# Earlier and longer TensorE warm-up, and a new order of the steps in a two-layer attention and expert kernel

### What does this kernel compute?

```python
# layer 0: norms ahead of each block
q = _ln(latents, sa_ln_g, sa_ln_b)
x = latents + _mha(q, q, sa_in_w, sa_in_b, sa_out_w, sa_out_b)
qc = _ln(x, ca_q_ln_g, ca_q_ln_b)
kv = _ln(tokens, ca_kv_ln_g, ca_kv_ln_b)
x = x + _mha(qc, kv, ca_in_w, ca_in_b, ca_out_w, ca_out_b)
return _fuse_moe(x, moe_ln_g, moe_ln_b, router_w, router_b, fc1_w, fc1_b, fc2_w, fc2_b)
...
# layer 1: norms behind each block, causal self-attention
x = _layernorm(x + _attn(x, x, x, sa_wq, sa_bq, sa_wk, sa_bk, sa_wv, sa_bv, sa_wo, sa_bo, True), ln1_g, ln1_b)
x = _layernorm(x + _attn(x, encoder_output, encoder_output, ca_wq, ca_bq, ca_wk, ca_bk, ca_wv, ca_bv, ca_wo, ca_bo, False), ln2_g, ln2_b)
x = _layernorm(x + _moe(x, router_w, router_b, e_w1, e_b1, e_w2, e_b2), ln3_g, ln3_b)
```

### What was edited?

TensorE waits for the first signal of `ident_ready` (the identity itself) and not for the second (VectorE's rounded copy `ident_r`), runs 32 products and not 20, and then waits for the second. The list is arranged anew; the first lines and the stretches around the norms of the two-tile halves (`caq`, `moe`) are shown. A step kind `fill` is defined and does not occur in the list. The amount of work of each other kind is unchanged.

```diff
-WARM_UP = 20
+WARM_UP = 32
...
 ORDER = """
-    norma sa; turn ctx1; normb sa; normc sa; norma ctx; normb ctx; turn sa; qproj 0 1 0; normc ctx; kproj 0 0 0;
-    kproj 0 0 1; turn ctx; qproj 0 0 0; qproj 0 0 1; ckproj 0; kproj 0 1 0; qproj 0 1 1; max 0 0 0; kproj 0 1 1;
-    max 0 0 0; vproj 0; max 0 0 0 *8; mt 0 0 0; max 0 0 0 *2; unit 0 0 0; max 0 0 1; max 0 0 0; max 0 0 1;
...
-    wsplit; max 0 1 1; oproj 0 0; max 0 1 1; unit 0 1 0; max 0 1 1; norma caq 0; resid 1 0; normb caq 0; max 0 1 1;
...
-    oproj 0 1; norma caq 1; normb caq 1; unit 1 0 0 *2; unit 1 0 1; normc caq 1; unit 1 0 1; av 1 0 0; oev 1 0 0;
-    turn caq 1; otr 1 0 0; qproj 1 1 0; qproj 1 1 1; av 1 0 1; max 1 1 0; oev 1 0 1; otr 1 0 1; max 1 1 0 *2;
-    aturn 1 0; qzero; max 1 1 0; max 1 1 1 *2; wsplit; max 1 1 1; mt 1 1 0; oproj 1 0; max 1 1 1; unit 1 1 0;
-    norma moe 0; mt 1 1 1; normb moe 0; normc moe 0; unit 1 1 0; unit 1 1 1 *2; resid 1 1; av 1 1 0; wsplit *2;
-    oev 1 1 0; turn moe 0; av 1 1 1; otr 1 1 0; oev 1 1 1; otr 1 1 1; fc1 0 0; wsplit; aturn 1 1; route 0 0;
...
+    norma ctx; norma sa; normb sa; normc sa; turn sa; resid 0 0; normb ctx; normc ctx; qproj 0 1 1; kproj 0 0 0;
+    turn ctx; qproj 0 0 0; kproj 0 0 1; qproj 0 0 1; qproj 0 1 0; kproj 0 1 0; vproj 0; ckproj 0; kproj 0 1 1;
+    max 0 0 0 *3; turn ctx1; max 0 0 0 *5; max 0 0 1; mt 0 0 0; max 0 0 0; max 0 0 1; unit 0 0 0; max 0 0 0 *2;
...
+    aturn 0 0; unit 0 1 0; max 0 1 1 *2; wsplit; unit 0 1 0; max 0 1 1; oproj 0 0; unit 0 1 0; norma caq 0;
+    unit 0 1 0; mt 0 1 1; av 0 1 0 *2; unit 0 1 1; normb caq 0; normc caq 0; max 0 1 1 *3; unit 0 1 1; av 0 1 0;
...
+    max 1 0 1; otr 0 1 0; wsplit; max 1 0 0; av 0 1 1; max 1 0 1; oev 0 1 1; max 1 0 0; otr 0 1 1; resid 1 0;
+    mt 1 0 1; aturn 0 1; mt 1 0 0; oproj 0 1; unit 1 0 0; norma caq 1; unit 1 0 0; unit 1 0 1; av 1 0 0;
+    normb caq 1; normc caq 1; oev 1 0 0; turn caq 1; otr 1 0 0; unit 1 0 1; qproj 1 1 0; qproj 1 1 1; av 1 0 1;
+    oev 1 0 1; max 1 1 0 *4; otr 1 0 1; max 1 1 1; mt 1 1 0; aturn 1 0; max 1 1 1; wsplit; max 1 1 1; oproj 1 0;
+    max 1 1 1; unit 1 1 0; norma moe 0; mt 1 1 1; normb moe 0; unit 1 1 0; wsplit; qzero; unit 1 1 1 *2; wsplit;
+    av 1 1 0; oev 1 1 0; normc moe 0; turn moe 0; av 1 1 1; oev 1 1 1; otr 1 1 0; otr 1 1 1; wsplit; fc1 0 0;
+    route 0 0; fc1 0 0; wsplit; aturn 1 1; fc1 0 0; rgate 0 0; fc2 0 0; resid 1 1; oproj 1 1; fc1 0 0 *2;
...
-            pe.wait_ge(ident_ready, 2)
+            pe.wait_ge(ident_ready, 1)
             for _ in range(WARM_UP):
                 pe.matmul(ps_o[:, 0:128], ident[:, :], ident[:, :], start=True, stop=True)
+            pe.wait_ge(ident_ready, 2)
```

More of the change, by code:

```diff
@@ L90 @@
 RING_KINDS = ("kproj", "qproj", "ckproj", "vproj", "cvproj", "mt", "otr", "aturn", "oproj", "turn", "route", "gturn",
-              "gbias", "max", "fc2")
-COUNTED = ("max", "mt", "unit", "av", "fc1", "fc2", "wsplit", "wload")
+              "gbias", "max", "fc2", "fill")
+COUNTED = ("fill", "max", "mt", "unit", "av", "fc1", "fc2", "wsplit", "wload")
 ORDER = """
-    norma sa; turn ctx1; normb sa; normc sa; norma ctx; normb ctx; turn sa; qproj 0 1 0; normc ctx; kproj 0 0 0;
-    kproj 0 0 1; turn ctx; qproj 0 0 0; qproj 0 0 1; ckproj 0; kproj 0 1 0; qproj 0 1 1; max 0 0 0; kproj 0 1 1;
-    max 0 0 0; vproj 0; max 0 0 0 *8; mt 0 0 0; max 0 0 0 *2; unit 0 0 0; max 0 0 1; max 0 0 0; max 0 0 1;
[L98 to L105, removed]
-    wsplit; max 0 1 1; oproj 0 0; max 0 1 1; unit 0 1 0; max 0 1 1; norma caq 0; resid 1 0; normb caq 0; max 0 1 1;
[L107 to L110, removed]
-    oproj 0 1; norma caq 1; normb caq 1; unit 1 0 0 *2; unit 1 0 1; normc caq 1; unit 1 0 1; av 1 0 0; oev 1 0 0;
-    turn caq 1; otr 1 0 0; qproj 1 1 0; qproj 1 1 1; av 1 0 1; max 1 1 0; oev 1 0 1; otr 1 0 1; max 1 1 0 *2;
-    aturn 1 0; qzero; max 1 1 0; max 1 1 1 *2; wsplit; max 1 1 1; mt 1 1 0; oproj 1 0; max 1 1 1; unit 1 1 0;
-    norma moe 0; mt 1 1 1; normb moe 0; normc moe 0; unit 1 1 0; unit 1 1 1 *2; resid 1 1; av 1 1 0; wsplit *2;
-    oev 1 1 0; turn moe 0; av 1 1 1; otr 1 1 0; oev 1 1 1; otr 1 1 1; fc1 0 0; wsplit; aturn 1 1; route 0 0;
[L116 to L130, removed]
@@ new lines @@
+    norma ctx; norma sa; normb sa; normc sa; turn sa; resid 0 0; normb ctx; normc ctx; qproj 0 1 1; kproj 0 0 0;
+    turn ctx; qproj 0 0 0; kproj 0 0 1; qproj 0 0 1; qproj 0 1 0; kproj 0 1 0; vproj 0; ckproj 0; kproj 0 1 1;
+    max 0 0 0 *3; turn ctx1; max 0 0 0 *5; max 0 0 1; mt 0 0 0; max 0 0 0; max 0 0 1; unit 0 0 0; max 0 0 0 *2;
+    unit 0 0 0; max 0 0 0; max 0 0 1; maskr; unit 0 0 0; max 0 0 0 *2; unit 0 0 0; max 0 0 1; max 0 0 0; av 0 0 0;
+    max 0 0 1; max 0 0 0; max 0 0 1; av 0 0 0; mt 0 0 0; resid 0 1; max 0 1 0; max 0 0 1; wsplit; unit 0 0 0;
@@ new lines @@
+    max 0 0 1; unit 0 0 0; max 0 1 0; max 0 0 1; max 0 1 0; unit 0 0 0; max 0 1 0; av 0 0 0; mt 0 0 1; max 0 1 0;
+    max 0 0 1; unit 0 0 0; unit 0 0 1; max 0 0 1 *2; max 0 1 0; av 0 0 0; max 0 1 0; max 0 0 1 *2; oev 0 0 0;
+    unit 0 0 1 *2; max 0 0 1 *2; max 0 1 0; unit 0 0 1; max 0 1 0; av 0 0 1; mt 0 0 1; max 0 1 1; max 0 1 0;
+    av 0 0 1; max 0 1 1; mt 0 1 0; unit 0 0 1; max 0 1 0; unit 0 0 1; max 0 1 0 *2; max 0 1 1; unit 0 1 0;
+    max 0 1 1; av 0 0 1; unit 0 0 1; max 0 1 0; unit 0 0 1; max 0 1 0; max 0 1 1; max 0 1 0; unit 0 1 0; max 0 1 1;
@@ new lines @@
+    av 0 0 1; max 0 1 1; mt 0 1 0; oev 0 0 1; unit 0 1 0; otr 0 0 1; unit 0 1 0; otr 0 0 0; max 0 1 1; av 0 1 0;
+    aturn 0 0; unit 0 1 0; max 0 1 1 *2; wsplit; unit 0 1 0; max 0 1 1; oproj 0 0; unit 0 1 0; norma caq 0;
+    unit 0 1 0; mt 0 1 1; av 0 1 0 *2; unit 0 1 1; normb caq 0; normc caq 0; max 0 1 1 *3; unit 0 1 1; av 0 1 0;
+    turn caq 0; unit 0 1 1; oev 0 1 0; max 0 1 1 *2; qproj 1 0 1; unit 0 1 1; mt 0 1 1; av 0 1 1; qproj 1 0 0;
+    max 1 0 1; unit 0 1 1 *2; av 0 1 1; cvproj 0; max 1 0 0; unit 0 1 1; max 1 0 1; unit 0 1 1; max 1 0 0; av 0 1 1;
@@ new lines @@
+    av 1 1 0; oev 1 1 0; normc moe 0; turn moe 0; av 1 1 1; oev 1 1 1; otr 1 1 0; otr 1 1 1; wsplit; fc1 0 0;
+    route 0 0; fc1 0 0; wsplit; aturn 1 1; fc1 0 0; rgate 0 0; fc2 0 0; resid 1 1; oproj 1 1; fc1 0 0 *2;
+    norma moe 1; normb moe 1; normc moe 1; fc2 0 0; fc1 0 0 *2; fc2 0 0; gturn 0 0; fc1 0 0; fc2 0 0; turn moe 1;
+    fc2 0 0 *2; route 0 1; fc2 0 0; rgate 0 1; fc1 0 1; watt 2; gbias 0 0; fc2 0 0; fc1 0 1; turn x1 0; fc1 0 1;
+    fc2 0 1; qproj 2 0 0; wload; kproj 2 1 0; qproj 2 0 1; fc1 0 1; gturn 0 1; fc1 0 1; kproj 2 0 0; fc2 0 1 *2;
@@ new lines @@
+    watt 3; max 2 0 0 *2; fc1 0 1; max 2 0 1; max 2 0 0; max 2 0 1; fc1 0 1; max 2 0 0; max 2 0 1; fc1 0 1;
+    max 2 0 0; fc2 0 1; max 2 0 0; fc2 0 1; wload; max 2 0 1; fc2 0 1 *2; max 2 0 1; fc2 0 1; gbias 0 1; max 2 0 1;
+    max 2 0 0; turn x1 1; max 2 0 1; resid 2 0; max 2 0 1; max 2 0 0; wload; kproj 2 0 1; wload; kproj 2 1 1;
+    max 2 0 0 *2; wload; max 2 0 0; wload; max 2 0 0 *5; max 2 0 1; mcols 2 0 0; max 2 0 1 *3; mt 2 0 0; max 2 0 1;
+    vproj 2; max 2 0 1; unit 2 0 0; max 2 0 1 *2; wload; unit 2 0 0; mcols 2 0 1; unit 2 0 0; mt 2 0 1; av 2 0 0;
@@ new lines @@
+    unit 2 0 0; unit 2 0 1 *2; av 2 0 0; oev 2 0 0; unit 2 0 1 *2; otr 2 0 0; ckproj 1; av 2 0 1 *2; oev 2 0 1;
+    otr 2 0 1; aturn 2 0; oproj 2 0; norma ln1; normb ln1; normc ln1; turn ln1; qproj 3 0 0; qproj 3 0 1;
+    max 3 0 0 *2; max 3 0 1 *2; mt 3 0 0; mt 3 0 1; unit 3 0 0 *2; cvproj 1; unit 3 0 1; wload; unit 3 0 1;
+    resid 3 0; av 3 0 0; oev 3 0 0; av 3 0 1; oev 3 0 1; otr 3 0 0; otr 3 0 1; aturn 3 0; oproj 3 0; norma ln2;
+    normb ln2; normc ln2; resid 4 0; turn ln2; route 1 0; rsoft 1 0; fc1 1 0 *4; rgate 1 0; fc2 1 0 *2; fc1 1 0;
@@ L131 @@
+    fc2 1 0; fc1 1 0; fc2 1 0; gturn 1 0; fc1 1 0; fc2 1 0; fc1 1 0; gbias 1 0; fc2 1 0 *3; norma ln3; normb ln3;
+    final
 """
@@ L764, in _ @@
                     ins.then_inc(bank_written, 1)
+                elif s[0] == "fill":
+                    pe.matmul(bank[:, 0:128], ident_r[:, :], ident_r[:, :], start=True, stop=True).then_inc(bank_written, 1)
+                    for i in range(1, 4):
+                        ins = pe.matmul(bank[:, i * 128:(i + 1) * 128], ident_r[:, :], ident_r[:, :],
+                                        start=True, stop=True)
+                    ins.then_inc(signals(s)[1], 1)
                 elif s[0] == "route":
```

### Where does the old version spend its time?

The page is one execution under the profiler, slowest core; times in us unless marked ns, Lnnn a source line. Parts: engine busy times, 40 slices in busy tenths (PEclk is TensorE's granted clock), DMA queues, the critical chain, the costliest instruction groups (busy, mean ns, idle before and its releaser), DMA issues.

```text
span 255.1 us, 4655 instructions; the slowest of 8 cores (249.9 to 255.1 us)
## 1 busy us (share of the span) xinstructions
PE 217.3 (85%) x1691; PEld 176.8 (69%) x1691; DVE 158.6 (62%) x500; ACT 138.0 (54%) x249; POOL 38.1 (15%) x64
## 2 busy tenths in 40 slices
PE   2977899999999975999999999999888845847991
PEld 2965385667768554476999998899687633626991
DVE  7647989999885694683543537744597244445235
ACT  8578034656669462347986566334325733305960
POOL 7004475000010550004001000000000052001000
PEclk9999859999999997579999999999979995555997
DMA  6913666100000025000000624225000000000000
GB/s 153 296 46 86 159 173 200 47 1 3 0 3 0 3 94 175 0 0 3 3 3 3 178 94 158 85 85 164 0 1 3 3 0 0 0 3 1 0 4 10
DMA packets 7391, 14.28 MB, mean 56 GB/s; under 512 B 883, under 2 KB 1736, under 8 KB 7368
## 3 DMA queue, kind: packets, MB, share of 16 engines
q1 hardware_dynamic: 7368, 13.97, 18.5%
HBM read 12.86 MB, written 0.07 MB: 51 GB/s over the span
## 4 chain that ended last, share of the span: by engine, by line
PE 67%; DVE 19%; issue 6%; ACT 5%; DMA 1%; SPq 1%; POOL 0%; DVEq 0%; POOLq 0%; ACTq 0%
PE ps_ring L826 13%; PE ps_o L741 8%; PE ps_sc L711 7%; PE ps_ring L645 7%; PE ps_ring L604 4%; PE ps_o L566 3%; PE ps_sc L811 3%; PE ps_sc L813 3%; PE ps_sc L812 3%; DVE k_m L907 2%; PE ps_sc L815 2%; PE ps_ring L560 2%; ACT hi_part L486 2%; DVE m_cols L953 2%; PE ps_ring L654 2%
## 5 line engine op out<-in xcount | busy, mean ns | idle before, releaser
L529 ACT ACTIVATE P<-ps_sc 128x1024 f32<-128x1024 f32 (+2 forms) x46 | 43.8, 988 | 42.2 <-PE ps_sc L711 33.0
L953 DVE TENSOR_REDUCE m_cols<-ps_ring 128x1 fp32r<-128x512 f32 x64 | 40.5, 682 | 3.7 <-PE ps_ring L645 3.6
L539 ACT ACTIVATE P<-ps_sc,cols 128x256 f32<-128x256 f32 (+1 forms) x96 | 34.1, 445 | 14.1 <-PE ps_sc L813 12.8
L826 PE MATMUL ps_ring<-w,P 128*128 128x128 f32 x320 | 39.3, 276 | 0.4 <-DVE k_m L907 0.4
L826 PEld LDWEIGHTS ps_ring<-w,P 128*128 128x128 f32 x320 | 37.3, 192 | 0.9 <-DVE k_m L907 0.6
L645 PE MATMUL ps_ring<-k_m,q 128*128 128x512 f32 x64 | 26.2, 473 | 2.7 <-DMA k_m<-k_st 1.3
L1076 DVE SCALAR_TENSOR_TENSOR x<-ps_ring,comb,x 128x128 f32<-128x128 f32 x39 | 12.2, 347 | 22.2 <-PE ps_ring L826 21.8
L486 ACT ACTIVATE hi_part<-ps_ring,cols 128x256 fp32r<-128x256 f32 (+2 forms) x40 | 18.0, 523 | 12.6 <-PE ps_ring L604 8.7
L711 PE MATMUL ps_sc<-q,k_m 128*128 128x256 f32 x128 | 21.6, 298 | 0.0
L711 PEld LDWEIGHTS ps_sc<-q,k_m 128*128 128x128 f32 x128 | 19.4, 198 | 2.5 <-issue 0.8
L741 PE MATMUL ps_o<-P,v_aug 128*32 128x256 f32 (+1 forms) x384 | 20.8, 348 | 0.0
(11 more groups left out here) (148 smaller groups left out, 376.4 us busy)
## 6 DMA issues: line engine op xcount, KB each, us to landing
w<-in_w SPq DMA_DIRECT2D x24, 256.0 KB, 3.3
watt<-in_watt SPq DMA_DIRECT2D x4, 512.0 KB, 5.8
w_raw<-in_w SPq DMA_DIRECT2D x8, 256.0 KB, 3.4
k_m<-k_st SPq DMA_DIRECT2D x8, 128.0 KB, 2.5
rows<-in_rows SPq DMA_DIRECT2D x1, 896.0 KB, 8.5
watt<-in_watt SPq DMA_DIRECT2D x4, 128.0 KB, 5.8
w_raw<-in_mask SPq DMA_DIRECT2D x2, 256.0 KB, 8.4
x<-in_x SPq DMA_DIRECT2D x1, 256.0 KB, 3.4
```

The costliest lines, as they stand in the source:

```text
L529: act.activation(P[t % PRING][0:p, :, 0:w], ps_sc[t % 2][0:p, :, 0:w], ACT.Exp, scale=float(HD) ** -0.5, **hidden_keys).then_inc(wide_done, 1)
L539: ins = act.activation(dst, src, ACT.Gelu, bias=col(COL_B1 + (L * E + e) * NC + c))
L826: ins = pe.matmul(bank[:, i * 128:(i + 1) * 128], hidden(P[t % PRING], L, c)[:, i * 128:(i + 1) * 128], w, start=c == 0, stop=c == NC - 1)
L953: dve.tensor_reduce(heads[:, t, g, j:j + 1], bank[:, :], AX.X, ALU.max, negate=True).then_inc(bank_done, 1)
```

### How long did it take before?

| | before |
|---|---|
| median of 3 runs | 255.68 us |
| the profiled execution's own time | 256.86 us |
| its span, slowest core (core 3) | 255.1 us |
| spans of the 8 cores | 249.9 to 255.1 us |
| TensorE busy | 217.3 us (85%) |
| VectorE busy | 158.6 us (62%) |
| ScalarE busy | 138.0 us (54%) |
| GpSimd busy | 38.1 us (15%) |
| mean granted clock of core 3 | 0.901 |

### What was expected?

The prediction took the kernel as bound by TensorE (217.3 of 255.1 us), except where chains of small dependent operations let it stand. Sum: 255.7 - 2.7 (second half's norm) - 0.5 (opening) - 0.5 (clock) = 252.0 us, range 248.8 to 255.4.

### What happened to the run time?

Run time went up by 1.7%.

| | before | after |
|---|---|---|
| median | 255.69 us (255.43 to 256.07, 4 runs) | 260.36 us (259.64 to 260.37, 4 runs) |
| ratio to before | | 1.0169, 95% interval 1.0142 to 1.0196 |
| the profiled execution's own time | 256.86 us | 260.37 us |
| its span, slowest core | 255.1 us (core 3) | 258.1 us (core 4) |
| TensorE / VectorE / ScalarE / GpSimd busy | 217.3 / 158.6 / 138.0 / 38.1 us | 219.4 / 160.6 / 138.1 / 38.1 us |

The changed kernel is 4.7 us slower. The busy times hardly move (of TensorE's 2.1 us more, 1.95 us are the longer warm-up, 8.99 us against 7.04 us): most of the loss is waiting, not work.

What follows compares the result with a forecast made beforehand.

Steps and rivals of the forecast that it cites:

- sentence on the opening: Opening: warm-up holds TensorE to 11.95 us, 2.9 us after the norm is done at 9.04 us; 0.5 us gain counted.
- Gain at the second half's norm: Norm `caq 1`, on the path: weight splits stretch its steps; in the new list none runs at 92 to 97 us; gain 2.7 us.
- The clock behind that norm: Query projections behind the second half's norm, at half clock before: a shorter idle may win up to 2 us, counted at 0.5.
- slow case of 256.6 us: Two splits at 71 to 75 us cost the first half's norm 2.7 us, opening loses 0.9 us; chance of slower 0.12.
- The warm-up: Opening: 32 products from 1.46 us on, with the later ones faster, end near 11.0 us, 0.9 us earlier.
- The additional projection ahead of the key copy: Opening: one more query projection ahead of the second key projection, whose copy the score products wait for; 0.9 us back.
- fuller use of VectorE: Opening: VectorE better used during the copy of the second key projection; perhaps 0.5 us gained.

### Why was the prediction wrong?

The forecast was 252.0 us, 3.7 us faster than before; the kernel took 260.36 us, 4.7 us slower.

**Main cause, missed.** In the new list the first step that needs data on VectorE is the statistics of the context's norm. The context's load was issued fourth and lands at 8.7 us on the slowest core (7.5 to 9.1 us over the cores), behind a 512 KB load of weights. VectorE works in order, so the tokens' norm, whose data had landed by about 4 us, waited with it and ended at 14.5 us and not at 9.0 us. Moved back behind the tokens' norm in the changed kernel, that one step brought the time from 260.36 to 254.18 us; put at the head of the old kernel, it made 260.77 us out of 255.7 us; with the step left in place but the load issued second, the kernel took 253.92 us. The failed step is the forecast's sentence on the opening: it took the end of the tokens' norm at 9.04 us from the old trace as given, counted only the warm-up against it, and never walked VectorE's part of the list, though it did so for GpSimd's.

**The loss came in two parts, and the second was the clock.** TensorE stood 4.1 us between the end of the warm-up and the late transpose, and ran at a granted clock of 0.52 from 16.2 to 22.2 us, nearly all of it at the lower of its two levels. With 46 warm-up products and not 32, which leave a gap of at most 1.2 us, the clock stayed at 1.00 and the stretch from the turned norm to the first score product shrank from 14.1 to 12.3 us on the median core (the whole kernel took 258.74 us, 1.6 us less, with intervals that overlap). The Trainium skill says, in "TensorE: Matmul & The Clock Gate", What's actually happening, that an idle array falls back from 2.4 to 1.2 GHz; this trace agrees, with 0.52 behind the 4.1 us in which TensorE stood.

**Gain at the second half's norm, right in size.** Forecast 2.7 us. On each kernel's slowest core, from the attention's output sum to the norm's last step, the old kernel took 6.08 us (91.17 to 97.25 us), the changed one 3.43 us (98.88 to 102.31 us): 2.65 us. No weight split ran beside it any more, as the forecast had it.

**The clock behind that norm, right but counted too low.** The forecast allowed 0.5 us of a possible 2 us for a shorter standstill ahead of the query projections. TensorE stood 2.68 us ahead of that norm's transposes in the old kernel and 0.51 us in the changed one. The eight query projection passes fell from 3.75 to 1.97 us; the granted clock of the slowest core was 0.50 from 100 to 108 us in the old kernel and 1.00 from 104 to 106 us, behind the same norm, in the changed one. The whole stretch from the second sum of the table below to the third fell from 19.34 to 14.04 us on the slowest cores, 2.65 us of it the norm. On the median core it fell from 17.9 to 14.0 us, which leaves 1.2 us beside the norm.

**The splits moved onto the other norm: named as a remote case, and it happened.** Two splits ran beside the first half's norm at 75 to 80 us and stretched steps of 0.16 us to 1.12, 0.52 and 1.14 us. With those two splits and their loads moved ahead, to about 40 to 45 us, and the late load already mended, the kernel fell from 254.18 to 251.14 us. So the change moved a collision of about 3 us from one norm to another. About 2.1 us of it are the stretched steps, on every core. The rest is the clock again: behind the 1.8 us in which TensorE waited for that norm, the changed kernel's slowest core ran from 84 to 86 us at a granted clock of 0.50, which cost it 1.6 us more, while six of the eight cores stayed at 1.00. The forecast knew both the pair of splits and their time, and put them only into its slow case of 256.6 us (which leaves out the 0.5 us that its own sum gives the clock); GpSimd's list had told that they would start right behind the residual, which is when that norm runs. The Trainium skill, "SBUF — State Buffer", Who interferes with whom, says that a VectorE instruction with two SBUF inputs contends with a GpSimd instruction that reads SBUF. The trace agrees: the two slowest products, each with two inputs in SBUF, end within 0.03 us of GpSimd's subtraction (77.73 and 77.70 us, 79.65 and 79.63 us).

**The warm-up, 0.9 us forecast, nothing measured.** The forecast had the longer warm-up end 0.9 us earlier. Alone in the old kernel it gives 255.96 us (ratio 1.0001, 0.9982 to 1.0020). The median core does start its first activation behind the warm-up 0.9 us earlier; the slowest gains 0.15 us there and is 0.7 us behind by its first score product (23.80 against 23.09 us).

**The additional projection ahead of the key copy, mis-sized.** Forecast 0.9 us back, and 0.5 us won by fuller use of VectorE. With the context's statistics moved back, the stretch from the turned norm to the first score product is 12.3 us on the median core against 10.6 us before, nearly 1.8 us longer. No run separates the projection from the other steps that changed places in this stretch. What follows pays part of it back, as the table shows.

Where the time lies on each one's slowest core, worked out as differences of start times in the traces (sums of `x` are the residual additions behind the four output projections of layer 0):

| us | before | changed | changed, context's statistics back | and two splits early |
|---|---|---|---|---|
| to the first score product | 23.1 | 30.2 | 24.6 | 25.1 |
| to the 1st sum of x | 47.0 | 44.4 | 44.5 | 45.7 |
| to the 2nd sum | 21.1 | 24.3 | 24.3 | 20.7 |
| to the 3rd sum | 19.3 | 14.0 | 14.0 | 14.7 |
| to the 4th sum | 16.4 | 17.7 | 17.8 | 17.8 |
| to the end | 128.2 | 127.4 | 127.4 | 126.9 |

The changed kernel with and without the late load differs in the first row alone, by 5.5 us; behind it both run alike to 0.1 us in every stage. The 2.5 us won in the second row and the 1.3 us lost in the fifth were not followed up. The columns before and changed differ by 3.0 us in all, and the medians by 4.7 us: the profiled execution of the kernel before took 256.86 us, 1.2 us above its median, and a span is shorter than the execution's own time.

### What carries over to other kernels?

When a list of steps is arranged anew, walk every in-order engine's part of it from the top, with the landing time of each load beside the step that waits for it; a step that is off the path where it stands becomes the path when it is put in front of one that is on it. Moving a GpSimd burst away from one critical chain of small VectorE steps is only a gain if it does not land on the next one; look where it starts, since GpSimd runs as early as its waits allow. A gap in TensorE's work can cost twice: the wait, and the half clock behind it. Here that was so in the opening and behind either slow norm, though not on every core.

### What did the runs show that was not expected?

- The context's load of 38.5 KB took 6.57 us from issue to landing as the fourth in its queue, behind 512 KB of weights. Issued second, it let VectorE begin on it at 3.5 to 4.2 us on all cores; one core waited for it, until 3.60 us.
- The same 32 warm-up products take 8.80 us on one core and 10.28 us on another in one execution. The first core began 16 passes from 3.5 to 5.5 us and 21 in the next 2 us, the other 11, 12 and then 19, so its pace rose some 3.5 us later. The rows give a granted clock of 1.00 for both all along, so they do not show the cause.
- Three small VectorE steps beside two splits, with the lower clock behind them, cost about 3 us of a 254 us kernel (254.18 to 251.14 us), about half as much as the late load.
